# Layer 2 of a part moved into the turn of its own layer 1; two wide buffers, nine product buffers

**Profiler page.** The page is one execution under the profiler, slowest core; times in us unless marked ns, Lnnn a source line. Parts: engine busy times, 40 slices in busy tenths (PEclk is TensorE's granted clock), DMA queues, the critical chain, the costliest instruction groups (busy, mean ns, idle before and its releaser), DMA issues. The chain is left out here.

```text
span 345.1 us, 6193 instructions
## 1 busy us (share of the span) xinstructions
PE 290.9 (84%) x2512; PEld 185.2 (54%) x2512; DVE 276.7 (80%) x160; ACT 149.6 (43%) x397; POOL 273.1 (79%) x166
## 2 busy tenths in 40 slices
PE   0004848999999999999999999999999999979985
PEld 0002525655555556666565666665656567556654
DVE  0014919999999999799999999799999985498830
ACT  1003172737273636437272729154545455280412
POOL 4777878899899897895989887977989995958930
PEclk9999696999999999999999999999999999999999
DMA  7486979596958394939476767649394920840000
GB/s 210 96 298 247 378 230 385 205 398 217 344 200 328 112 383 129 402 111 331 180 273 256 281 256 279 265 152 372 99 378 152 391 79 19 322 198 1 2 0 2
DMA packets 21807, 77.30 MB, mean 224 GB/s; under 512 B 4145, under 2 KB 11185, under 8 KB 13458
## 3 DMA queue, kind: packets, MB, share of 16 engines
q1 hardware_dynamic: 16018, 73.47, 55.8%
q0 software_dynamic: 4096, 1.06, 2.8%
q10 hardware_dynamic: 1664, 2.36, 2.4%
HBM read 74.78 MB, written 2.10 MB: 223 GB/s over the span
## 5 line engine op out<-in xcount | busy, mean ns | idle before, releaser
L290 DVE TENSOR_TENSOR z<-ps_x,wide 128x2048 f32<-128x2048 f32 x111 | 248.3, 2282 | 41.2 <-DMA wide<-x_rows 24.0
L444 PE MATMUL ps_y<-z,w 128*64 128x256 f32 x1776 | 211.7, 390 | 46.4 <-DVE z L290 46.1
L444 PEld LDWEIGHTS ps_y<-z,w 128*64 128x64 f32 x1776 | 128.1, 140 | 122.1 <-issue 49.8
L234 POOL TENSOR_TENSOR z_own<-x_copy,wide 128x2048 f32<-128x2048 f32 x33 | 150.5, 4566 | 19.1 <-PE ps_y L444 10.2
L219 POOL DMA_INDIRECT x<-in_tables_dram,idx x128 | 122.0, 953 | 35.3 <-issue 34.3
L322 ACT ACTIVATE ps_x<-ps_y 64x256 f32<-64x256 f32 x128 | 45.7, 357 | 117.0 <-PE ps_y L444 114.3
L444 PE MATMUL ps_y<-z_own,w 128*64 128x256 f32 x528 | 62.1, 379 | 0.0
L322 ACT ACTIVATE x_copy<-ps_y 64x256 f32<-64x256 f32 x128 | 48.5, 379 | 3.2
L444 PEld LDWEIGHTS ps_y<-z_own,w 128*64 128x64 f32 x528 | 38.1, 137 | 18.9
L322 ACT ACTIVATE x<-ps_y 64x256 f32<-64x256 f32 x32 | 12.2, 380 | 44.6 <-PE ps_y L444 44.2
L322 ACT ACTIVATE both<-ps_y 64x256 f32<-64x256 f32 x64 | 24.2, 379 | 1.6
(11 more groups left out here) (12 smaller groups left out, 18.1 us busy)
## 6 DMA issues: line engine op xcount, KB each, us to landing
wide<-x_rows SPq DMA_DIRECT2D x64, 1024.0 KB, 8.8
base<-x_rows SPq DMA_DIRECT2D x16, 256.0 KB, 2.9
x<-in_tables_dram,idx POOLq DMA_INDIRECT x128, 4.5
x_rows<-x SPq DMA_DIRECT2D x16, 128.0 KB, 1.8
w<-in_w_dram ACTq DMA_DIRECT2D x1, 1024.0 KB, 7.7
top<-in_W_top_dram ACTq DMA_DIRECT2D x1, 512.0 KB, 8.0
top1a<-in_W_top_dram ACTq DMA_DIRECT2D x1, 256.0 KB, 7.0
w<-in_w_pairs_dram ACTq DMA_DIRECT2D x1, 160.0 KB, 2.6
```

The lines of the kernel that those rows point to most:

```text
L234: nc.gpsimd.tensor_tensor(z_own[:, n % OWN_SLOTS], one[:].unsqueeze(1).broadcast_to([P, 4, PW]), wide[part % WIDE_SLOTS][:, 4 * g:4 * g + ...
L290: nc.vector.tensor_tensor(z[:, n % ZSLOTS], one.unsqueeze(1).broadcast_to([P, 4, PW]), wide[part % WIDE_SLOTS][:, a:b, :], ALU.mult).then_ ...
L444: mm = nc.tensor.matmul(ps_y[K * c:K * c + K, bank, 0:HALF], weights, moving[:, c * HALF:(c + 1) * HALF], start=t == 0, stop=t == total - 1)
```

**Old kernel.**

| what | value |
|---|---|
| time, median of 3 runs | 346.78 us (345.57 to 347.65) |
| the profiled execution | 346.86 us timed, span 345.1 us |
| TensorE matmuls busy | 290.9 us (84%) |
| VectorE busy | 276.7 us (80%) |
| GpSimd busy | 273.1 us (79%) |
| ScalarE busy | 149.6 us (43%) |
| wide products on VectorE | 111 of 2282 ns |
| wide products on GpSimd | 33 of 4566 ns |
| indirect gathers on GpSimd | 128 of 953 ns |
| granted TensorE clock | 0.979 of full speed on average |

**Task.**

```python
e = jnp.stack([tbl_0[ids[:, 0]], ..., tbl_31[ids[:, 31]]], axis=1)     # 512, 32, 16
x0 = xk = e
for W in (W0, W1, W2):                       # W0: 32,32,64   W1, W2: 32,64,64
    xk = relu(einsum('bmd,bhd,mhk->bkd', x0, xk, W))
    outs.append(sum(xk, axis=2))
h = concatenate(outs + [dense_ctx], axis=1)  # 512, 208
h = maximum(h @ W_top1 + b_top1, 0)
h = maximum(h @ W_top2 + b_top2, 0)
y = h @ W_top3
```

**Modification.** In turn `it` the list of stages has layer 1 of part `it`, layer 0 of part `it + 1`, and layer 2 of part `it` in place of part `it - 1`; the seventeenth turn, which held only layer 2 of the last part, is gone. The wide tiles have two buffers in place of three. VectorE's products have nine buffers in place of five. The parts in which VectorE makes all of layer 2 are 0, 5 and 9 in place of 4 and 8; those in which GpSimd makes two of its groups are 13, 14 and 15 in place of 12, 13 and 14. The reduction of layer 2's result and the steps of the MLP follow one part earlier, and `copy_base` follows the two buffers.

```diff
@@ -29,24 +29,22 @@
 TILES = F * K // P
 
 GROUPS = {0: [(0, 4), (4, 5)], 1: [(0, 4), (4, 8), (8, 12), (12, 16)], 2: [(0, 4), (4, 8), (8, 12), (12, 16)]}
-WIDE_SLOTS, ZSLOTS, OWN_SLOTS, Y_BANKS = 3, 5, 2, 3
-
-PLAIN, LATE = (4, 8), (12, 13, 14)
+WIDE_SLOTS, ZSLOTS, OWN_SLOTS, Y_BANKS = 2, 9, 2, 3
+
+PLAIN, LATE = (0, 5, 9), (13, 14, 15)
 
 GATHER_AHEAD = 3
-GATHERS = [10, 7, 7, 7, 7, 10, 7, 7, 7, 10, 7, 7, 7, 4, 0, 0, 0]
+GATHERS = [10, 7, 7, 7, 7, 10, 7, 7, 7, 10, 7, 7, 7, 4, 0, 0]
 MLP_PARTS = 4
 
 
 def stages():
     yield 0, 0
-    for it in range(PARTS + 1):
-        if it < PARTS:
-            yield 1, it
-        if it + 1 < PARTS:
-            yield 0, it + 1
-        if it > 0:
-            yield 2, it - 1
+    for part in range(PARTS):
+        yield 1, part
+        if part + 1 < PARTS:
+            yield 0, part + 1
+        yield 2, part
 
 
 STAGES = list(stages())
@@ -235,14 +233,14 @@
                                         wide[part % WIDE_SLOTS][:, 4 * g:4 * g + 4, :], ALU.mult).then_inc(z_pool, 1)
 
             gather(0, GATHER_AHEAD * S)
-            for it in range(PARTS + 1):
+            for it in range(PARTS):
                 first = GATHER_AHEAD * S + sum(GATHERS[:it])
                 for product in POOL_PRODUCTS:
                     if product[:2] == (1, it):
                         multiply(*product)
                 gather(first, first + GATHERS[it] // 2)
                 for product in POOL_PRODUCTS:
-                    if product[:2] == (2, it - 1):
+                    if product[:2] == (2, it):
                         multiply(*product)
                 gather(first + GATHERS[it] // 2, first + GATHERS[it])
 
@@ -291,10 +289,9 @@
                                             wide[part % WIDE_SLOTS][:, a:b, :], ALU.mult).then_inc(z_vector, 1)
                     if layer == 1 and g == 0 and part > 0:
                         reduce01(part - 1)
-                    if layer == 1 and g == 1 and part > 1:
-                        reduce2(part - 2)
+                    if layer == 1 and g == 1 and part > 0:
+                        reduce2(part - 1)
             reduce01(PARTS - 1)
-            reduce2(PARTS - 2)
             reduce2(PARTS - 1)
 
         @block.scalar
@@ -365,12 +362,12 @@
                     if part > 0:
                         act.wait_ge(reduced2, part)
                     relu(x3, low, bank, x3_ready)
-                if (layer == 0 and part < 2) or (layer == 2 and part + 3 < PARTS):
-                    copy_base(part + (1 if layer == 0 else 3))
-                chunk, rest = divmod(part - MLP_PARTS - 1, MLP_PARTS)
+                if (layer, part) == (0, 0) or (layer == 2 and part + 2 < PARTS):
+                    copy_base(part + (1 if layer == 0 else 2))
+                chunk, rest = divmod(part - MLP_PARTS, MLP_PARTS)
                 if layer == 1 and chunk >= 0 and rest == 0:
                     mlp(1, chunk)
-                chunk, rest = divmod(part - MLP_PARTS - 2, MLP_PARTS)
+                chunk, rest = divmod(part - MLP_PARTS - 1, MLP_PARTS)
                 if layer == 0 and chunk >= 0 and rest == 0:
                     mlp(2, chunk)
                 chunk, rest = divmod(part - MLP_PARTS, MLP_PARTS)
```

**Effect.** Change in run time: +12.7%.

The changed kernel takes 389.83 us (median of 4 runs, 389.35 to 392.51) beside 346.29 us for the kernel before in the same comparison. The ratio is 1.1268, 95% interval 1.1203 to 1.1333: 12.7% slower. The profiled run has a span of 387.5 us, against 345.1 us.

A forecast was written before the change was run, and what follows sets the result against it. VectorE was taken to bound steady work before; the change closes a chain each turn. x2 of part 0 at 46.6 plus 310 us of turns, then 12.6 and 10.2: 380 us span, 381 timed, 378 with shorter groups; range 368 to 390.

The forecast's parts named there:

- The chain of one turn: From x2 to next x2: VectorE 14.5 us, TensorE's last two groups 1.9 us each, ScalarE 1.50 us, handovers 0.1: 20.0 us.
- the three parts with all of layer 2 on VectorE: Turns in which VectorE makes all four layer 2 products: 22.2 us each.
- 22.8 us follow the last x2: After x2 of part 15: GpSimd's two products and the last group 12.6 us, then 10.2 us to the span's end.
- nine product buffers don't help: Ahead of layer 2 VectorE lacks its input, not a buffer, so more product buffers gain nothing.
- two wide ones cost nothing: The freed wide buffer is reloaded with the same lead as before, so going from three to two costs nothing.
- The start: Part 0's x2 stays ready at 46.6 us; layer 2 then comes at once, which gains some microseconds.
- 10 x 20.0: Ten ordinary turns between x2 of part 0 and of part 15, each priced at 20.0 us.
- x2 of part 0 ready: Part 0's x2 is ready at 46.6 us, which the change leaves be.
- turns of parts 13 and 14: GpSimd makes two products in a row, 10.7 us; five TensorE groups and 1.5 us make 21.8 us a turn.
- The last 3 us: TensorE's groups nearer 1.8 us, as in runs of them, bring 381 us timed down to 378.
- strongest way to the other side: TensorE and VectorE so decoupled that x2 comes during layer 0, and the start gains 7 us: 341 us; chance of faster 0.04.
- a lower clock from TensorE's gaps: Gaps of TensorE lower its clock, making the kernel slower still, to 390 us; no chance of its own given.

**Why the time rose, and where the prediction was too low.**

**The main cause.** The change makes layer 2 of a part wait for the layer 1 of the same turn, with only layer 0 of the next part in between. Three runs isolate it. The kernel before with this wait added, and nothing else changed, took 386.24 us against 347.16. The changed kernel with the wait pointed at the part before, and all else in place, took 351.45 us. The changed kernel with the old buffer counts took 392.01 us, no better than the changed one. In the trace VectorE stands idle 2.46 us ahead of a layer 2 and the turn is 19.82 us, where it was 17.40. From the first x2 to the last, fifteen turns, the changed kernel took 317.8 us and the kernel before 276.0 (46.6 to 322.6). Of these 41.8 us the gap makes 15 x 2.42 = 36, by estimate. The rest is in part one more turn in which VectorE makes all of layer 2 (2.2 us) and a lower clock in four turns (2.1 us).

**The chain of one turn.** The prediction built the turn from x2 to the next x2: six wide products and two reductions of VectorE, the last two groups of TensorE and four relus, 20.0 us. It measured 19.82. This step held to 1%, and so did these: that the three parts with all of layer 2 on VectorE take 22.2 us (22.02), and that 22.8 us follow the last x2 (22.9). That nine product buffers don't help and two wide ones cost nothing was right as far as the run with both old counts can tell (392.01 against 389.83 us). The start, which was said to gain some microseconds, gained 3 to 4: the small product of layer 0 of part 2 began at 60.1 us before and at 65.7 us now, with the 8.9 us of layer 2 of part 0 and a reduction already done.

**The step that failed.** "10 x 20.0" priced the ten ordinary turns as if each were the clean chain. The prediction said 378 us (368 to 390), the median is 389.83, and the ratio of 1.1268 applied to the 346.78 us of before gives 390.8, above the range. The stretches, against the sum of 380 us of span:

| stretch | predicted us | measured us |
|---|---|---|
| x2 of part 0 ready | 46.6 | 46.8 |
| ten ordinary turns | 200.0 | 206.5 |
| three turns with four products on VectorE | 66.6 | 66.1 |
| turns of parts 13 and 14 | 43.6 | 45.2 |
| from x2 of part 15 to the end | 22.8 | 22.9 |
| span | 380 | 387.5 |

- Three of the ten turns, those of parts 4, 8 and 12, hold steps of the MLP and take 21.88 us, 2.06 us more than a clean one: 6.2 us in all. With the MLP of the first three chunks left out each fell to 20.34 us, at a lower clock, and the kernel to 385.11 us. This cost is not new. The kernel before paid it too, as its own timeline shows (the product of layer 1 behind the first reduction in two following turns, and the reduction of x3 between):

```profile
142.59 2.28 DVE L290 TENSOR_TENSOR z<-ps_x,wide 128x2048 f32<-128x2048 f32 x1
...
146.94 0.68 DVE L263 TENSOR_REDUCE pooled<-x 64x32 f32<-64x512 f32 x1 [2.07 <-ACT x L322]
...
162.16 2.28 DVE L290 TENSOR_TENSOR z<-ps_x,wide 128x2048 f32<-128x2048 f32 x1
```

- That turn took 162.16 - 142.59 = 19.57 us in place of 17.40, with a wait of 2.07 us for x3 in it. The prediction took its 17.40 us from a turn without an MLP and put the MLP at nothing.
- Four others (parts 1, 2, 3 and 11) take 20.34 us and not 19.82, 2.1 us in all. They are the ordinary turns without an MLP in which TensorE's granted clock was lower. The windows of the changed kernel, from one layer 2 to the next, of a turn at 20.35 us and one at 19.82 us (columns: stretch, its us, then PE, PEld, DVE, ACT and POOL busy, granted clock, share of DMA, GB/s):

```profile
89.19:109.54 20.35, 18.26 (x150) 12.69 (x148) 17.43 (x11) 8.77 (x24) 15.77 (x9) 0.92 0.59 223
...
173.78:193.60 19.82, 17.00 (x150) 10.38 (x148) 17.33 (x10) 8.76 (x24) 15.78 (x9) 1.00 0.58 222
```

- The turns of parts 13 and 14, with two products in a row on GpSimd, took 1.6 us more than the sum had. In the first of them TensorE's group behind these products took 2.83 us in place of 1.90, at a granted clock of 0.66, and the five groups up to the next x2 took 10.6 us, where the sum had 9.5. The late wide tiles of part 15, for which VectorE waited 5.12 us, matter less than they look: with the last four gathers put ahead of GpSimd's two products of part 13 that wait went, but these two turns together fell only from 45.24 to 44.79 us.
- The last 3 us were taken off the sum (381 timed to 378) because TensorE's groups run nearer 1.8 us in long rows. The clean turn bears this out: the last two groups of a layer 1 took 3.7 us together and not 3.8, and the turn 19.82 us and not 20.0. So without it the sum would have come nearer by luck alone: ten clean turns are 198.2 us, and what was missing from them is 206.5 - 198.2 = 8.3 us, the 6.2 of the MLP and the 2.1 of the clock.
- From span to timed the prediction had 1 us; it is 1.8 in the kernel before and 1.9 in the profiled run of the changed one.

The prediction's strongest way to the other side, that x2 would come during layer 0, did not happen: x2 came 2.4 us after layer 0 had ended. Its other one, a lower clock from TensorE's gaps, did happen, in part. The mean granted clock fell from 0.979 to 0.952 in the profiled runs.

**What to carry to other kernels.**

When a change puts a producer and its consumer nearer together in every engine's queue, add up the chain from one hand-over to the next over all engines, and compare it with the busiest engine's turn: here 19.8 against 17.4 us, while more buffers in between did nothing. Then walk this chain through the turns that hold something extra (a side computation, a doubled product on a slower engine), and look in the trace of before for what they cost already: here a turn with an MLP took 19.57 us in place of 17.40 before the change, and 21.88 in place of 19.82 after it. A wait that vanishes in one turn can be given back in the next: look at the chain over two turns before you price it.

**What the runs showed of the hardware.**

TensorE's clock fell in some turns and not in others with the same work and the same idle time directly ahead. The windows of the changed kernel, same columns, both right behind 1.77 us in which TensorE was idle:

```profile
91.60:95.00 3.40, 3.37 (x18) 2.40 (x20) 3.40 (x2) 3.20 (x9) 3.40 (x1) 0.58 0.69 253
176.20:180.00 3.80, 3.62 (x32) 2.31 (x32) 3.80 (x2) 3.58 (x10) 3.80 (x1) 1.00 0.66 235
```

In the first stretch the mean clock was 0.58, near the lower level (1.2 GHz of 2.4), and 18 matmul records were made in 3.4 us; in the second it was full, and 32 were made in 3.8 us. The lower clock made x3 late by 0.8 us, VectorE's reduction waited 0.43 us for it, and the turn became 0.5 us longer. Which turns are hit differs: the turns of parts 1 and 2 took 20.34 us in the changed kernel and about 19.8 in the one with the last four gathers put first, which does the same work there. The mean differs from execution to execution. In six executions of this latter kernel, the three with a mean granted clock of 0.956 took 391.10 to 392.27 us, the two with 0.964 took 388.19 and 390.50, and the one with 0.969 took 388.09. What decides which turns are hit stays open. In the kernel before, TensorE waited at most 0.7 us for VectorE between 60 and 280 us, and the clock was 1.00 in every window from 60 to 330 us. The Trainium skill, TensorE: Matmul & The Clock Gate, section A second HAM failure mode: psum-queue depth-cycling, tells of a bf16 kernel that cycled through PSUM banks, in which frequent small idle times between groups of matmuls made the clock go to and fro between the two levels. By that a kernel with small gaps in every turn can run partly at the lower level. The windows of this case agree as far as that: with a gap of 1.77 us in both, the clock was 0.92 over one turn and 1.00 over the other.
